# Swapping the operands of the second attention's value product in a decoder layer, with its denominators from VectorE and the first attention's values in token order

## The chip, the cores and the metric

One core of a Trainium2 chip runs the whole layer. The metric is the device time of one execution in microseconds. Three timed runs of the kernel before gave 315.57, 315.95 and 316.18 us; the median is 315.95.

## What is computed

A decoder layer over x (32 sequences, 64 tokens, 128 features) in float32: attention over itself, attention over a context, and a feed-forward part with one expert per sequence, each followed by adding the input and a layer norm. Cut to what the change touches:

```python
# first attention: 16 heads of 64, bias by relative position, no mask
scores = einsum('bhqd,bhkd->bhqk', x @ Wq, x @ Wk) + position_bias
attn = softmax(scores) @ (x @ Wv)
x1 = layernorm(x + attn @ Wo)
# second attention: 16 heads of 8, windows of 32 tokens that also see the window before
q = x1 @ W_q.T + b_q;  k = ctx @ W_k.T + b_k;  v = ctx @ W_v.T + b_v
sim = where(causal & valid & mask, q * 8**-0.5 @ k.T, finfo.min)
x2 = layernorm(x1 + (softmax(sim) @ v) @ W_o.T + b_o)
# feed-forward: each sequence's last token picks one of 8 experts
x3 = layernorm(x2 + 0.3 * (gelu(x2 @ W1[e] + b1[e]) @ W2[e] + b2[e]) @ Wo_ffn + ...)
```

## The kernel before

A tile is two sequences, 128 tokens on the partitions, so there are 16 tiles. Every engine has its own list of instructions, and semaphores alone tie them together. The work is a pipeline over tiles: `step(t)` finishes the first attention of tile t and starts its second, while it does the softmax of the second attention of tile t-1, its output and norm, and the scores and the softmax of the first attention of tile t+1. Steps 0 and 1 stand ahead of a loop, which runs six times over two steps each (tiles 2 to 13, the even one first), and steps 14 and 15 stand behind it. The feed-forward tail follows, with `up`, `gelus`, `down` and `tile`; its first products already run in step 15.

Between its own products a step of TensorE holds fill work for the next pair of tiles, in `unit`: an even step makes the products Y (queries and keys of two heads, `y_unit`, 12 products of 256 columns a pair of units), an odd step makes V (`v_unit`, L1045, three products of 512 columns) and the context's keys (`k_product`, L1081). x is split for this into a high and a low part, `xhi` by ScalarE (L316) and `xlo` by GpSimd (L588). Steps 14 and 15 have no such fill; they hold products of the expert weights (`w2wo`) and the first `up` products.

The order of the second attention in a step: `max2` and `sub2` on VectorE for tile t-1 (L690, L695), `exp2` on ScalarE (L339), eight 128x128 blocks transposed on TensorE in two halves into the banks G (`transposes`, L1027), copied out by ScalarE (`pt2_out`, L343), then `pv2` (L1093). In `pv2` the transposed probabilities are stationary, 64 columns for one of the two sequences b, and `vbd` moves: a block-diagonal pair of heads with 8 value columns and one column of ones for each head, 18 columns. The output has tokens on its partitions and gives the values and the denominators. `out_norm` (L721) adds `corr` from `padding` (L714, for window 0, whose padded keys count) to the denominators, takes 16 reciprocals a row and multiplies. `out_transpose`, `ot_out`, `out_product` and `residual2` (L1101, L349, L1106, L734) bring it to z2, `statistics2` and `variance2` follow, GpSimd takes the power -0.5 (`scale2`, L576), and `norm2` (L750) makes x2s on VectorE. `x2_transpose` (L1110) and `x2t_out` put x2 transposed into place for the feed-forward part; `keep2` keeps a copy.

In the first attention `scores1` (L1066) runs 32 products on the four 64x64 quarters of TensorE, the bank of SC chosen by the half of the rows that it reads (`par`). V holds the keys' tokens of sequence b from the partitions 0 to 63 or 64 to 127 by the heads' parity, so each unit of values is copied out of PSUM in two pieces of 64 rows, by `v_out` (L322) on ScalarE and, for unit 2, by `values2` (L709) on VectorE. q goes from TR through `qs` on VectorE (L863), then follow the scores of the second attention (L1289) and `mask2` (L682). `v_product` (L1084) makes the context values for the next tile in bank G[:, 1], which the output product used before; so it waits for `z2_ok`. The transposes of p1 then go into TR, which `mask2` has to have read.

## Time and profile before

The profiled execution took 316.18 us, and its span, from the first to the last instruction, is 314.4 us.

| | |
|---|---|
| median of three runs | 315.95 us |
| profiled execution, span | 316.18 us, 314.4 us |
| TensorE (matrix products, PE) busy | 281.5 us, 90% |
| VectorE (DVE) busy | 244.3 us, 78% |
| ScalarE (ACT) busy | 206.9 us, 66% |
| GpSimd (POOL) busy | 103.5 us, 33% |
| chain that ended last | PE 61%, issue 11%, DVE 9%, ACT 7% |

A row of a timeline has the start and the length in us, the engine, the line, the operation and its tiles, and in brackets how long the engine stood idle before it and who released it. A fp32 product shows as two records of PE. Ends of PE records are modelled: an instruction that depends on them starts close to the row's end, while the next product can start up to 0.2 us before it. Groups by line have the shapes, the count, the busy time and the mean of one in ns, and the idle time before them.

### The profile page before, as it was taken

What the parts mean: (1) busy time and instruction counts of PE and PEld (TensorE: products, weight loads), DVE (VectorE), ACT (ScalarE), POOL (GpSimd) and SP (SyncE); (2) the same over time, 40 slices, a digit from 0 to 9 for tenths busy, and PEclk for the clock granted to TensorE, in tenths of its full rate; (3) what the DMA queues carried; (4) which work ended last, traced back from release to release, by engine and by line L of the source; (5) the groups of instructions that cost most, each with busy time, mean ns of one, the idle gap of its engine ahead of it and who ended that gap; (6) DMA issues with size and microseconds to landing.
All of it is one profiled execution on the core that took longest, in us unless ns stands there. A gap on an engine that the chain in (4) does not pass through costs nothing.

```text
span 314.4 us, 12069 instructions
## 1 busy us (share of the span) xinstructions
PE 281.5 (90%) x4744; PEld 237.2 (75%) x4744; DVE 244.3 (78%) x679; ACT 206.9 (66%) x439; POOL 103.5 (33%) x170
## 2 busy tenths in 40 slices
PE   8948897999989998998999999999999797989893
PEld 8936786698768886887787778777976685977672
DVE  0647676797889889988989898989898888474873
ACT  3726675585767676777577667667676665798644
POOL 4004122424152425243433343424323224112535
PEclk9987998799999999999999999999999799999998
DMA  7660029000010000001000100010000000531312
GB/s 240 142 169 2 2 61 257 26 4 3 19 36 0 17 14 19 0 17 33 1 0 17 33 0 0 17 33 0 0 17 17 2 2 2 202 138 44 115 57 58
DMA packets 19481, 14.26 MB, mean 45 GB/s; under 512 B 6712, under 2 KB 16960, under 8 KB 19456
## 3 DMA queue, kind: packets, MB, share of 16 engines
q1 hardware_dynamic: 18048, 13.06, 13.8%
q10 hardware_dynamic: 1280, 0.67, 1.0%
q8 instruction: 16, 0.26, 0.3%
q0 software_dynamic: 128, 0.20, 0.2%
q14 instruction: 9, 0.07, 0.1%
HBM read 8.66 MB, written 1.57 MB: 33 GB/s over the span
## 4 chain that ended last, share of the span: by engine, by line
PE 61%; issue 11%; DVE 9%; ACT 7%; SPq 4%; POOL 3%; DMA 2%; DVEq 0%; ACTq 0%; POOLq 0%
PE TR L1254 9%; PE AV L1023 7%; PE AV L1024 5%; PE AV L1025 5%; PE G L1097 4%; PE G L1031 4%; PE AV L1227 3%; PE SC L1076 3%; PE TR L1031 3%; PE TR L1289 3%; ACT V L327 2%; SPq L244 2%; DMA bias<-rel_scratch 2%; DVE mx L692 2%; POOL rs L578 1%
## 5 line engine op out<-in xcount | busy, mean ns | idle before, releaser
L571 POOL TENSOR_TENSOR p<-s,rc 128x512 f32<-128x512 f32 x32 | 33.3, 1043 | 46.8 <-DVE rc L674 46.8
L320 ACT ACTIVATE Y<-AV 128x512 f32<-128x512 f32 x48 | 28.6, 597 | 20.3 <-PE AV L1025 19.1
L1254 PE MATMUL TR<-wo,at 128*64 128x128 f32 x512 | 32.3, 279 | 2.7 <-issue 2.0
L1254 PEld LDWEIGHTS TR<-wo,at 128*64 128x64 f32 x512 | 28.1, 138 | 5.5 <-issue 3.2
L595 POOL TENSOR_TENSOR rs<-ve,half 128x1 f32<-128x1 f32 x16 | 8.8, 550 | 70.8 <-DVE ve L843 70.8
L1023 PE MATMUL AV<-xhi,whi 128*128 128x256 f32 x96 | 30.0, 312 | 0.1
L562 POOL TENSOR_TENSOR kbd<-ktb,headmask 128x256 f32<-128x256 f32 x32 | 18.9, 613 | 32.8 <-DVE s L697 32.8
L327 ACT ACTIVATE V<-AV 64x512 f32<-64x512 f32 x32 | 18.9, 590 | 15.4 <-PE AV L1025 14.8
L650 DVE TENSOR_TENSOR s<-SC,bias 128x512 f32<-128x512 f32 x32 | 20.6, 686 | 9.5 <-DMA bias<-rel_scratch 7.4
L1024 PE MATMUL AV<-xlo,whi 128*128 128x256 f32 x96 | 26.8, 279 | 0.0
L1025 PE MATMUL AV<-xhi,wlo 128*128 128x256 f32 x96 | 26.8, 279 | 0.0
L403 ACT ACTIVATE pt<-TR 128x512 f32<-128x512 f32 x32 | 17.4, 595 | 11.8 <-PE TR L1031 11.8
L337 ACT ACTIVATE s<-s 128x512 f32<-128x512 f32 x32 | 19.2, 639 | 6.9 <-DVE s L662 6.9
L1227 PE MATMUL AV<-pt,V 64*64 64x64 f32 x1024 | 19.2, 224 | 3.7 <-issue 3.7
L1076 PEld LDWEIGHTS SC<-Y 64*64 64x64 f32 x1024 | 17.2, 140 | 6.7 <-issue 6.6
L668 DVE TENSOR_REDUCE sm<-s 128x8 f32<-128x512 f32 x32 | 21.6, 676 | 0.2 <-ACT s L337 0.2
L1227 PEld LDWEIGHTS AV<-pt,V 64*64 64x64 f32 x1024 | 17.1, 138 | 5.9 <-issue 4.7
L1076 PE MATMUL SC<-Y 64*64 64x64 f32 x1024 | 19.4, 227 | 2.1 <-ACT V L327 1.4
L692 DVE TENSOR_REDUCE mx<-s 128x8 f32<-128x512 f32 x32 | 20.4, 679 | 0.9 <-issue 0.8
L1031 PE MATMUL G<-ident,s 128*128 128x128 f32 x128 | 18.9, 282 | 2.2 <-ACT s L341 2.0
L1023 PEld LDWEIGHTS AV<-xhi,whi 128*128 128x128 f32 x96 | 18.1, 188 | 3.6 <-ACT Y L320 2.5
L662 DVE TENSOR_TENSOR s<-s,mx 128x512 f32<-128x512 f32 x32 | 20.6, 682 | 0.1
(196 smaller groups left out, 770.4 us busy)
## 6 DMA issues: line engine op xcount, KB each, us to landing
wsel<-w SPq DMA_DIRECT2D x14, 257.0 KB, 2.3
ctxt<-in_ctxT SPq DMA_DIRECT2D x8, 128.0 KB, 2.3
xk<-in_x SPq DMA_DIRECT2D x8, 128.0 KB, 2.2
w<-in_W SPq DMA_DIRECT2D x1, 1024.0 KB
wsel<-in_W2T SPq DMA_DIRECT2D x1, 1024.0 KB
out_x<-x SPq DMA_DIRECT2D x16, 64.0 KB, 1.5
xt_in<-in_xT SPq DMA_DIRECT2D x7, 128.0 KB, 2.5
w<-in_Wq SPq DMA_DIRECT2D x2, 256.0 KB, 3.7
```

Source lines behind the costliest of these rows:

```text
L320: A(Y[:, :, u, :], y_bank(u).rearrange("p (a t) -> p a t", a=2), ACT.Copy).then_inc(s["y_sb"], 1)
L327: A(V[par * S:(par + 1) * S, u // 2, b, :], bank[b * S:(b + 1) * S, :], ACT.Copy).then_inc(s["v_sb"], 1)
L571: pl.tensor_tensor(p1[:, js, :, :].rearrange("p j b k -> p (j b) k"), s1[:, js, :, :].rearrange("p j b k -> p (j b) k"), rc1[:, js, :].rea ...
L668: v.tensor_reduce(sm1[:, js, :].rearrange("p j b -> p (j b)"), flat(s1[:, js, :, :]), axis=AX, op=ALU.add).then_inc(s["s1_sum"], 1)
L692: v.tensor_reduce(mx2[:, heads(hh)], s2[:, heads(hh), :], axis=AX, op=ALU.max).then_inc(s["s2_mx"], 1)
L1023: mm(out, lhi, rhi, start=True, stop=False)
L1024: mm(out, lhi, rlo, start=False, stop=False)
L1025: return mm(out, llo, rhi, start=False, stop=True)
L1031: last = nc.tensor.transpose(dst[:, hh, j * P:(j + 1) * P], src(4 * hh + j), ident[:, :])
L1076: last = mm(SC[b * S:(b + 1) * S, par, j * S:(j + 1) * S], Y[rows, 0, j, toks], Y[rows, 1, j, toks], start=True, stop=True)
L1227: last = mm(AV[half * S:(half + 1) * S, par, (2 * m + b) * S:(2 * m + b + 1) * S], V[rows, c, b, j * HD:(j + 1) * HD], pt1[rows, j, b * S: ...
L1254: last = mm(TR[b * S:(b + 1) * S, 0, 0:D], at[:, j // 4, j % 4, b, :], wo[:, j, :], start=(j == 0), stop=(j == J - 1))
```

## The change

In `pv2` the operands are swapped: for each of two sequences, four groups g of four heads and the two halves `odd` of a group, 32 columns of `vbd` are stationary and 64 columns of the probabilities move. The output has the 128 features on the partitions and the tokens in the columns, in four groups of 32 partitions. It is thus transposed already; the ones in `vbd` are gone. The denominators come from two sums on VectorE (`sum2`); `recip2` takes the reciprocal of 128 elements a row, each denominator eight times, and `scale_transpose` turns this on TensorE. ScalarE copies pv2's output to SBUF (`pv_out`), and `out_norm` is one product of the two.

`padding` moves to GpSimd except for the last tile. qs (`qs_out`) and x2s (`norm2`) move to ScalarE as scale and bias, for which GpSimd makes `nb2`; the x2s of the last two tiles stay on VectorE. Out_product stands behind the scores of the second attention, residual2 behind the first `mask2`, `sum1` of the first half behind x1.

The values of the first attention are kept in token order: an odd unit of V reads x from token 64 on, for which xT holds 192 columns per tile (the first 64 once more), so the whole 128x512 bank is copied by one instruction, all four units on ScalarE. `scores1` takes its bank by `par ^ b` and orders the quarters 0,1,1,0; the bias is loaded by three DMAs to fit, and `wo` is read by halves swapped for the second sequence.

The diff, cut to what the text speaks of:

```diff
-            for b in range(2):
-                sp.dma_start(bias[b * S:(b + 1) * S, :, :, :].rearrange("p j a k -> p (j a) k"),
-                             bass.AP(scratch.tensor, S - 1, [[NREL - 1, S], [S * NREL, H], [1, S]])
-                             ).then_inc(s["c_bias"], 16)
+            sp.dma_start(bias[0:S, :, :, :].rearrange("p j a k -> p (j a) k"),
+                         bass.AP(scratch.tensor, S - 1, [[NREL - 1, S], [S * NREL, H], [1, S]])
+                         ).then_inc(s["c_bias"], 16)
+            for side in range(2):
+                sp.dma_start(bias[S:P, :, side, :],
+                             bass.AP(scratch.tensor, S - 1 + (1 - side) * S * NREL,
+                                     [[NREL - 1, S], [2 * S * NREL, J], [1, S]])).then_inc(s["c_bias"], 16)
...
             def v_out(q, u, bank):
 
                 act.wait_ge(s["v_ps"], 4 * q + u + 1)
-                par = u % 2
-                for b in range(2):
-                    A(V[par * S:(par + 1) * S, u // 2, b, :], bank[b * S:(b + 1) * S, :], ACT.Copy
-                      ).then_inc(s["v_sb"], 1)
+                A(V[:, u // 2, u % 2, :], bank, ACT.Copy).then_inc(s["v_sb"], 1)
...
-            def ot_out(t):
-                act.wait_ge(s["ot_ps"], t + 1)
-                A(ot[:, :], G[:, 1, 0:P], ACT.Copy).then_inc(s["ot_sb"], 1)
+            def qs_out(t):
+                act.wait_ge(s["q_ps"], t + 1)
+                A(qs[:, :], TR[:, 0, 0:P], ACT.Identity, bias=xbqs[:, 0:1], scale=float(np.float32(XD ** -0.5))
+                  ).then_inc(s["q_ok"], 1)
+
+            def norm2(t):
+                act.wait_ge(s["nb2_ok"], t + 1)
+                need(act, s["x2_keep"], t)
+                need(act, s["x2t_ps"], t)
+                A(x2s[:, :], z2[:, :], ACT.Identity, bias=nb2[:, 0:1], scale=rs2[:, 0:1]).then_inc(s["x2_ok"], 1)
+
+            def pv_out(t):
+                act.wait_ge(s["pv2_ps"], t + 1)
+                A(on[:, :], G[:, 0, 0:P], ACT.Copy).then_inc(s["on_ok"], 1)
...
+                if not isinstance(t, int) or t >= 2:
+                    norm2(t - 2)
...
                         v_out(q + 1, 1, v_bank(1))
+                        v_out(q + 1, 2, v_bank(2))
...
+                qs_out(t)
                 if final:
                     gelus(1)
                 if prev:
-                    ot_out(t - 1)
+                    pv_out(t - 1)
...
                 pl.tensor_tensor(rs2[:, :], ve2[:, :], half[:, :], ALU.pow).then_inc(s["rs2_ok"], 1)
+                if not isinstance(t, int) or t < NT - 2:
+                    pool.wait_ge(s["rs2_ok"], t + 1)
+                    apart(pool, s["wait_apart"])
+                    pl.tensor_scalar(nb2[:, :], mv2[:, 0:1], rs2[:, 0:1], -1.0, ALU.mult, ALU.mult
+                                     ).then_inc(s["nb2_ok"], 1)
+
+            def padding(t):
+
+                pool.wait_ge(s["s2_mx"], 2 * t + 2)
+                need(pool, s["den_ok"], t)
+                apart(pool, s["wait_apart"])
+                pl.tensor_scalar(corr[:, :], mx2[:, :], -NEG, w0flag[:, 0:1], ALU.is_equal, ALU.mult
+                                 ).then_inc(s["corr_ok"], 1)
...
                 key_block(t, c, q)
+                if prev:
+                    padding(t - 1)
...
-                    v.tensor_tensor(vbd[rows, c, :, :, par * VW:par * VW + XD],
-                                    G[rows, 1, 0:D].rearrange("p (b m d) -> p b m d", b=2, m=J),
-                                    xbv[rows, :].rearrange("p (m d) -> p m d", m=J).unsqueeze(1
-                                        ).broadcast_to([S, 2, J, XD]), ALU.add).then_inc(s["vbd_ok"], 1)
-
-            def values2(q, bank):
-                dve.wait_ge(s["v_ps"], 4 * q + 3)
-                for b in range(2):
-                    v.tensor_copy(V[0:S, 1, b, :], bank[b * S:(b + 1) * S, :]).then_inc(s["v2_sb"], 1)
+                    v.tensor_tensor(vbd[rows, c, :, 0:RG:RG - 1, par * XD:(par + 1) * XD],
+                                    G[rows, 1, 0:D].rearrange("p (n m d) -> p n m d", n=2 * RG, m=2),
+                                    xbv[rows, :].rearrange("p (n m d) -> p n m d", n=2 * RG, m=2), ALU.add
+                                    ).then_inc(s["vbd_ok"], 1)
...
+            def sum2(t, hh):
+                dve.wait_ge(s["s2_exp"], 2 * t + hh + 1)
+                v.tensor_reduce(sm2[:, heads(hh)], s2[:, heads(hh), :], axis=AX, op=ALU.add).then_inc(s["s2_sum"], 1)
+
+            def recip2(t):
+
+                dve.wait_ge(s["s2_sum"], 2 * t + 2)
+                dve.wait_ge(s["corr_ok"], t + 1)
+                v.tensor_tensor(den[:, :], sm2[:, :], corr[:, :], ALU.add).then_inc(s["den_ok"], 1)
+                dve.wait_ge(s["den_ok"], t + 1)
+                v.reciprocal(rc2[:, :, :], den[:, :].unsqueeze(2).broadcast_to([P, H, XD])).then_inc(s["rc2_ok"], 1)
+
             def out_norm(t):
-
-                dve.wait_ge(s["pv2_ps"], t + 1)
-                dve.wait_ge(s["corr_ok"], t + 1)
-                o = G[:, 0, 0:H * VW].rearrange("p (h w) -> p h w", h=H)
-                v.tensor_tensor(den[:, :].unsqueeze(2), o[:, :, XD:VW], corr[:, :].unsqueeze(2), ALU.add
-                                ).then_inc(s["den_ok"], 1)
-                dve.wait_ge(s["den_ok"], t + 1)
-                v.reciprocal(rc2[:, :], den[:, :]).then_inc(s["rc2_ok"], 1)
-                dve.wait_ge(s["rc2_ok"], t + 1)
-                v.tensor_tensor(on[:, :, :], o[:, :, 0:XD], rc2[:, :].unsqueeze(2).broadcast_to([P, H, XD]), ALU.mult
-                                ).then_inc(s["on_ok"], 1)
+                dve.wait_ge(s["on_ok"], t + 1)
+                dve.wait_ge(s["rct_ps"], t + 1)
+                v.tensor_tensor(ot[:, :], G[:, 1, 0:P], on[:, :], ALU.mult).then_inc(s["ot_ok"], 1)
 
             def residual2(t, c):
                 dve.wait_ge(s["wox_ps"], t + 1)
                 dve.wait_ge(s["x1b_ok"], t + 1)
+                need(dve, s["x2_ok"], t)
                 v.tensor_tensor(z2[:, :], G[:, 1, 0:D], x1b[:, c, :], ALU.add).then_inc(s["z2_ok"], 1)
...
-                if prev:
-                    padding(t - 1)
                 if final:
                     dve.wait_ge(s["sel_ok"], 1)
                     first = [expert(u) for u in range(4)]
                     max1(t + 1, 1)
                     sub1(t + 1, 0)
                     sub1(t + 1, 1)
+                if prev:
+                    sum2(t - 1, 0)
 
                 dve.wait_ge(s["wo_ps"], t + 1)
                 dve.wait_ge(s["xk_ld"], 16 * (q + 1))
                 v.bn_aggr(mv1[:, :], st1[:, :]).then_inc(s["mv1_ok"], 1)
                 dve.wait_ge(s["mv1_ok"], t + 1)
                 v.tensor_scalar(ve1[:, :], mv1[:, 1:2], EPS, None, ALU.add).then_inc(s["ve1_ok"], 1)
-                if nxt:
-                    sum1(t + 1, 0)
+                if prev:
+                    sum2(t - 1, 1)
                 dve.wait_ge(s["rs1_ok"], t + 1)
                 need(dve, s["x1b_ok"], t)
                 need(dve, s["x1t_ps"], t)
                 v.tensor_scalar(x1[:, :], z1[:, :], mv1[:, 0:1], rs1[:, 0:1], ALU.subtract, ALU.mult
                                 ).then_inc(s["x1_ok"], 1)
+                if prev:
+                    recip2(t - 1)
                 if nxt:
+                    sum1(t + 1, 0)
                     recip1(t + 1, 0)
-                if prev:
-                    out_norm(t - 1)
-                if fill and odd:
-                    values2(q + 1, v_bank(2))
                 if nxt and not fill:
                     route_probs(0)
                     route_index(0)
                     route_onehot(0)
 
-                dve.wait_ge(s["q_ps"], t + 1)
-                v.tensor_scalar(qs[:, :], TR[:, 0, 0:P], xbq[:, 0:1], float(np.float32(XD ** -0.5)), ALU.add, ALU.mult
-                                ).then_inc(s["q_ok"], 1)
                 if nxt:
                     sum1(t + 1, 1)
                 if nxt and not fill:
                 if nxt:
                     recip1(t + 1, 1)
                 if prev:
-                    residual2(t - 1, 1 - c)
+                    out_norm(t - 1)
                 mask2(t, 0)
                 if prev:
-                    statistics2(t - 1)
+                    residual2(t - 1, 1 - c)
                 mask2(t, 1)
                 if prev:
+                    statistics2(t - 1)
                     variance2(t - 1)
                 if nxt:
                     value_block(t + 1, 1 - c)
-                if prev:
+                if final:
                     norm2(t - 1)
 
 
...
-            values2(0, TR[:, 0, :])
...
             def v_unit(q, u, bank):
 
-                toks = slice((u // 2) * P, (u // 2 + 1) * P)
+                c, toks = u // 2, slice((u % 2) * S, (u % 2) * S + P)
                 cols = slice((u % 2) * 512, (u % 2 + 1) * 512)
-                split3(bank, xhi[:, toks], xlo[:, toks], wvhi[:, cols], wvlo[:, cols]).then_inc(s["v_ps"], 1)
+                split3(bank, xhi[:, c, toks], xlo[:, c, toks], wvhi[:, cols], wvlo[:, cols]).then_inc(s["v_ps"], 1)
...
-                        for par in range(2):
+                        for par in (b, 1 - b):
                             rows = slice(par * S, (par + 1) * S)
-                            last = mm(SC[b * S:(b + 1) * S, par, j * S:(j + 1) * S], Y[rows, 0, j, toks],
+                            last = mm(SC[b * S:(b + 1) * S, par ^ b, j * S:(j + 1) * S], Y[rows, 0, j, toks],
...
             def pv2(t, c):
                 pe.wait_ge(s["pt2_sb"], 2 * t + 2)
-                for m in range(J):
-                    for b in range(2):
-                        last = mm(G[b * S:(b + 1) * S, 0, m * 2 * VW:(m + 1) * 2 * VW], pt2[:, m, b * S:(b + 1) * S],
-                                  vbd[:, c, b, m, :], start=True, stop=True)
+                for b in range(2):
+                    for odd in range(2):
+                        for g in range(RG):
+                            last = mm(G[g * 32:(g + 1) * 32, 0, b * S:(b + 1) * S],
+                                      vbd[:, c, RG * b + g, 2 * odd:2 * odd + 2, :].rearrange("p a d -> p (a d)"),
+                                      pt2[:, 2 * g + odd, b * S:(b + 1) * S], start=(odd == 0), stop=(odd == 1))
                 last.then_inc(s["pv2_ps"], 1)
 
-            def out_transpose(t):
-                pe.wait_ge(s["on_ok"], t + 1)
-                nc.tensor.transpose(G[:, 1, 0:P], on[:, :, :].rearrange("p h d -> p (h d)"), ident[:, :]
-                                    ).then_inc(s["ot_ps"], 1)
+            def scale_transpose(t):
+                pe.wait_ge(s["rc2_ok"], t + 1)
+                nc.tensor.transpose(G[:, 1, 0:P], rc2[:, :, :].rearrange("p h d -> p (h d)"), ident[:, :]
+                                    ).then_inc(s["rct_ps"], 1)
 
             def out_product(t):
-                pe.wait_ge(s["ot_sb"], t + 1)
+                pe.wait_ge(s["ot_ok"], t + 1)
                 mm(G[:, 1, 0:D], ot[:, :], xwo[:, :], start=True, stop=True).then_inc(s["wox_ps"], 1)
...
-                            for par in range(2):
-                                rows = slice(par * S, (par + 1) * S)
-                                last = mm(AV[half * S:(half + 1) * S, par, (2 * m + b) * S:(2 * m + b + 1) * S],
-                                          V[rows, c, b, j * HD:(j + 1) * HD], pt1[rows, j, b * S:(b + 1) * S],
+                            for side in range(2):
+                                rows = slice(side * S, (side + 1) * S)
+                                last = mm(AV[half * S:(half + 1) * S, side, (2 * m + b) * S:(2 * m + b + 1) * S],
+                                          V[rows, c, side ^ b, j * HD:(j + 1) * HD], pt1[rows, j, b * S:(b + 1) * S],
...
-                        last = mm(TR[b * S:(b + 1) * S, 0, 0:D], at[:, j // 4, j % 4, b, :], wo[:, j, :],
+                        last = mm(TR[b * S:(b + 1) * S, 0, 0:D], at[:, j // 4, j % 4, b, :], wo[:, 4 * (j // 4 ^ b) + j % 4, :],
...
-                if prev:
-                    out_transpose(t - 1)
                 between(3)
                 if prev:
-                    out_product(t - 1)
+                    scale_transpose(t - 1)
 
                 pe.wait_ge(s["q_ok"], t + 1)
...
                     last.then_inc(s["s2_ps"], 1)
+                if prev:
+                    out_product(t - 1)
...
```

## Rows read from the trace of the kernel before

**Rows 1.** Busy time by stretch: one pass of the loop; duration, then each engine.
```profile
107.95:138.34 30.39, 28.56 (x541) 24.27 (x542) 26.95 (x68) 21.08 (x43) 11.10 (x18) 1.00 0.05 13
```
**Rows 2.** Timeline of TensorE, odd half of that pass.
```profile
118.83 0.50 PE L1023 MATMUL AV<-wvhi,xhi 128*128 128x512 f32 x1 [0.48 <-ACT V L327]
...
120.92 0.45 PE L1289 MATMUL TR<-kbd,qs 32*64 32x256 f32 x4
...
122.51 1.09 PE L1031 MATMUL TR<-ident,p 128*128 128x128 f32 x8 [0.46 <-DVE s L685]
...
124.63 0.33 PE L1112 MATMUL AV<-ident,x2s 128*128 128x128 f32 x1
```
**Rows 3.** Timeline of VectorE, odd half of that pass.
```profile
115.79 0.29 DVE L836 TENSOR_TENSOR z<-TR,xk 128x128 f32<-128x128 f32 x1 [0.57 <-PE TR L1254]
...
117.60 0.35 DVE L849 TENSOR_SCALAR x<-z,mv,rs 128x128 f32<-128x128 f32 x1
...
118.62 1.40 DVE L712 COPY V<-AV 64x512 f32<-64x512 f32 x2
...
121.77 0.69 DVE L685 TENSOR_TENSOR s<-TR,maskadd 128x512 f32<-128x512 f32 x1 [0.22 <-PE SC L1289]
```
**Rows 4.** Timeline of ScalarE, start of the even half.
```profile
127.62 0.62 ACT L341 ACTIVATE s<-s 128x512 f32<-128x512 f32 x1
```
**Rows 5.** Timeline of all engines, step 14 and the start of step 15.
```profile
256.16 0.35 DVE L849 TENSOR_SCALAR x<-z,mv,rs 128x128 f32<-128x128 f32 x1
...
257.19 0.14 DVE L767 TENSOR_REDUCE ls<-pexp 26x1 f32<-26x8 f32 x1
...
260.71 0.67 DVE L685 TENSOR_TENSOR s<-TR,maskadd 128x512 f32<-128x512 f32 x1
...
263.60 0.30 PE L1112 MATMUL AV<-ident,x2s 128*128 128x128 f32 x1 [1.01 <-DVE x2s L754]
```
**Rows 6.** Groups by line, TensorE: shapes, count, busy us and mean ns, idle.
```profile
L1076 PE MATMUL SC<-Y 64*64 64x64 f32 x1024 | 19.4, 227 | 2.1 <-ACT V L327 1.4 <-issue 0.7
...
L1097 PE MATMUL G<-vbd,pt 128*64 128x18 f32 x512 | 17.8, 213 | 0.0
```
**Rows 7.** Groups by line, shapes apart, of VectorE, ScalarE and GpSimd.
```profile
L668 DVE TENSOR_REDUCE sm<-s 128x8 f32<-128x512 f32 x32 | 21.6, 676 | 0.2 <-ACT s L337 0.2
...
L674 DVE RECIPROCAL rc<-sm 128x8 f32<-128x8 f32 x32 | 6.4, 199 | 0.6
L863 DVE TENSOR_SCALAR qs<-TR,xbq 128x128 f32<-128x128 f32 x16 | 5.6, 348 | 7.3 <-PE TR L1269 7.1
...
L729 DVE RECIPROCAL rc<-den 128x16 f32<-128x16 f32 x16 | 4.1, 253 | 0.5
...
L769 DVE RECIPROCAL lr<-ls 4x1 f32<-4x1 f32 x1 | 0.2, 151 | 0.0
...
L327 ACT ACTIVATE V<-AV 64x512 f32<-64x512 f32 x32 | 18.9, 590 | 15.4 <-PE AV L1025 14.8
...
L333 ACT ACTIVATE ktb<-AV,xbk 128x256 f32<-128x256 f32 x7 | 3.3, 473 | 0.2
...
L376 ACT ACTIVATE x<-x,nb,rs 128x128 f32<-128x128 f32 x6 | 3.0, 493 | 4.3 <-POOL nb L608 4.3
...
L608 POOL TENSOR_SCALAR nb<-mv,rs 128x1 f32<-128x1 f32 x6 | 1.6, 265 | 0.6
```
**Rows 8.** Timeline of TensorE, even half of that pass.
```profile
135.66 0.45 PE L1289 MATMUL TR<-kbd,qs 32*64 32x256 f32 x4
```
**Rows 9.** The chain that ended last, ahead of step 0.
```profile
14.73 5.32 DMA bias<-rel_scratch
...
28.69 0.60 ACT V L327
```
**Rows 10.** Timelines of ScalarE and TensorE, step 15.
```profile
272.54 0.92 ACT L384 ACTIVATE ht<-AV,wsel 128x64 f32<-128x64 f32 x4
...
273.95 1.06 PE L1145 MATMUL AV<-x2t,wsel 128*128 128x128 f32 x8
```

83 lines of the change are left out of this document (45 added, 38 removed).

## The prediction

> **What bounds the kernel now.** I read the busy time by stretch first. One pass of the loop (two tiles) takes 30.39 us and TensorE is busy in 28.56 of them, VectorE in 26.95, ScalarE in 21.08 [rows 1]. TensorE is the bound, but VectorE has only 3.4 us to spare per pass. Next the groups by line for prices, then the timelines of both halves of one pass, to find where TensorE stands still and for whom.
>
> In the odd half it waits 0.48 us for ScalarE to empty a bank of values, and about 0.4 ahead of the transposes of p1 at 122.51 [rows 2], which need TR, so the first mask addition of VectorE at 121.77 [rows 3]. The even half has two short waits at its start, for x2s and for the second exponential (from 127.62 [rows 4]), and is packed with products of Y from there. After the loop (tiles 14 and 15) nothing fills TensorE: the chain runs through VectorE, and x2's transpose at 263.60 waits 1.01 us for it [rows 5].
>
> **The change, part by part.** All times are positions in that profiled pass (107.95 to 138.34) or in the last two tiles.
>
> *pv2.* Before: 16 products, 64 stationary columns, 18 moving; 32 records a tile (512 in all [rows 6]), which the chain of work shows in issue for 0.89 us, 27.8 ns apart. After: 16 products, 32 stationary and 64 moving columns. No row has 32-column tiles. scores1, with 64 records of 64 moving columns in 1.09 to 1.16 us (17 to 18 ns each, four tiles side by side), is the nearest [rows 6]: 32 records make 0.55, plus some 0.1 for a first record after a change of tile shape. I take 0.65, a gain of 0.24. Ends: 0.45, and 1.7 us if the four column groups run in turn (16 products at four times scores1's 27 ns per 64-column share). What follows pv2 waits anyway: z1 starts 115.79 and x1 ends 117.95 [rows 3], set by the last product with wo, so x1's transpose, at 118.07 now, can gain under 0.1. In the even half the slack is 0.15. A pv2 anywhere below 0.75 is worth the same.
>
> *Values of the first attention.* ScalarE's copies of 64 rows cost 0.59 each [rows 7], and the same groups show 128 rows by 512 columns at 0.60; two per unit become one, and the pair that VectorE made (118.62, 1.40 us for two [rows 3]) becomes one on ScalarE. The third v product starts at 118.2 instead of 118.83 [rows 2]. V's copy of unit 2 now stands ahead of x1t on ScalarE, but takes the place of the second copy of unit 1, so x1t doesn't move. V is written with rotated tokens: xt is 384 columns instead of 256, some 0.1 us more for xhi and 0.2 for xlo, both hidden behind v and p1 work of the same stage.
>
> *qs on ScalarE.* Identity with a bias took 0.473 for 256 columns [rows 7]; for 128 I estimate 0.37 (between 0.28 and 0.49), as long as on VectorE. In the odd half q ends near 119.3 and qs near 119.8. The transpose and the product with xwo that stood ahead of the scores shrink to one transpose, the product goes behind them. So the scores of the second attention start at about 119.95 instead of 120.92 [rows 2]: the 0.6 of the value copy and 0.37 of the product.
>
> *Denominators.* VectorE gets two sums of 512 elements a tile (0.676 each, 0.6 in a row), and the reciprocal goes from 16 to 128 elements. 1, 8 and 16 elements take 151, 199 and 253 ns [rows 7], so 6.8 ns an element: 128 take 1.02 us. A price as for other 128-column operations (0.35) is the lower end. Off VectorE go qs (0.35 [rows 7]), norm2 (a form like x1's, 0.35 [rows 3]), padding (16 elements, some 0.2) and, in odd halves, the 1.40. Per pass the sums add 2.4, the reciprocals 1.5, and 3.3 leave: VectorE ends near 27.6 of 30.4. What counts is its order. From x1 at 117.60: den, reciprocal until 119.04, then sum1 and reciprocal twice (0.84 each by the starts), out_norm at 120.7, mask2 at 120.9. The scores would have allowed 120.75. Still 0.9 earlier than 121.77.
>
> *residual2 behind mask2.* The product of values and context for the next tile (v_product) needs z2, which is now made after the first mask addition: 120.9 + 0.61 + 0.28, then v_product 0.38; transposes of p1 at 122.2 instead of 122.51. TensorE idles about 0.85 between. Most of the 0.97 is gone here.
>
> *norm2 over GpSimd and ScalarE.* ve2 is at 123.1. rs2 0.55, nb2 0.27 [rows 7], then ScalarE 0.49 by L376 [rows 7] behind pt1's copies, with hand-overs: x2s at 124.65, so x2's transpose at 124.7, against 124.63 [rows 2]. Products of Y, their copies and the second exponential hang on it. The exponential gains 0.2 only, since VectorE's subtraction is no longer late while the copy of Y still stands ahead of it [rows 4]. Net of the odd half and this junction: 0.2.
>
> *Even half.* wo -0.2, x1's transpose -0.35 (it waits 0.1 for x1), scores -0.6 from 135.66 [rows 8], since qs now queues behind two copies of Y on ScalarE. VectorE gets to out_norm at 135.7 (x1 24.7 us into the pass, den, 1.02, two sums with reciprocals), ready at 136.05; out_product sits in TensorE's queue ahead of Y's units 6 and 7, so 0.32 us of standing still plus 0.25 for the product moved here. The pass ends 0.04 earlier. Six passes: **-0.2 us**.
>
> *Ahead of the loop.* The second copy of the start's last unit of values, 0.60 us from 28.69, stands on the chain of work that ended last, ahead of scores1 [rows 9]: that copy goes, **-0.6**. The bias comes by three DMAs instead of two, and its landing (5.32 us from 14.73) holds the chain [rows 9]; one issue more is 0.43 to 0.65 in SyncE's list, the bytes are the same: **+0.3** (between -0.1 and +0.7). Tile 1 gains 0.9 until its scores, as above, and keeps **-0.2**.
>
> *Tile 14.* No products cover VectorE. From x1 (256.16) to mask2 (260.71) lie 4.55 us now, with the routing from 257.19 [rows 5]. After: den and reciprocal 1.4 with x1, sum1 and reciprocal 0.85, routing 2.25, sum, b2 and reciprocal 0.9, out_norm 0.23: 5.6, mask2 at 261.8, +1.1. residual2 and v_product behind it put p1's transposes at 263.1; then ve2 263.85, rs2, nb2, norm2 behind pt1's copies: x2's transpose at 265.5 instead of 263.60 [rows 5], and the products w2wo, the exponentials and wo follow it: **+1.9**.
>
> *Tile 15.* qs_out stands ahead of gelus(1) on ScalarE. That one starts at 272.54 now; qs needs q, from 273.34, so it starts near 274.1, and up(3), at 273.95 [rows 10], needs its bank: scores +0.87, less 0.24 for pv2. Then residual2 and the variance behind the masks: +0.37. Together **+1.0**. Behind it ScalarE's queue sets the pace, and sums and reciprocal fit into 3 us of idle VectorE: 0.
>
> *Sum* against the profiled execution, 316.18 us (span 314.4 and 1.8 around it): -0.6 + 0.3 - 0.2 - 0.2 + 1.9 + 1.0 = +2.2, so 318.4. The median of the runs is 0.23 below that execution: **318.1**.
>
> **Rivals.**
> (A) VectorE's queue doesn't hold: the wide reciprocal costs 0.35, or the sums hide. Then out_norm is ready when TensorE gets there: 0.32 in the even half and 0.1 in the odd one, 0.4 per pass, -2.5 over six, and -0.8 in tile 14. +2.2 - 3.3 = -1.1: about 314.9, and down to 313 if TensorE's other waits also close. For it: VectorE has slack by the windows [rows 1]. Against: three row prices lie on one line [rows 7].
> (B) scores1 gets slower. It now writes one PSUM bank from two groups of rows at a time, where each bank had one. If those two run in turn, 1.09 becomes 2.2 for 15 tiles: +16, 334. It decides from 0.1 us a tile. For it: every product of the trace keeps one bank per row group, so nothing shows it free. Against: the two write different partitions. The Trainium skill, TensorEngine Tiling (Array Packing), section Restrictions and Gotchas, says that different row tiles cannot access the same PSUM bank at once; by it the time would be this rival's, against the forecast's 1.09 unchanged. No run here shows it.
> (C) The four column groups of pv2 don't overlap: 1.7 instead of 0.65, 0.95 beyond the slack on 13 tiles, +12: 330. Against: eight groups of the second attention's scores (32 rows by 64 columns) do overlap; but none has four streams through the same rows.
> (D) The last tiles cost less than worked out, since their order has slack that I don't see: within 0.6 of now.
>
> **How the numbers follow.** Forecast 0.50 (315 to 320.5: of it slower 0.38, same 0.08, faster 0.04), A 0.28 (faster 0.25, same 0.03), B 0.07, C 0.07, D 0.08 (same 0.05, faster 0.03). A measurement of this kernel can tell 0.2%, 0.6 us, from no change. Faster 0.32, same 0.16, slower 0.52. The range leaves out B, C and the ends of A: 313.4 to 322.0. The forecast's own is 315 to 320.5.
>
> **What would show it.** A loop pass of 30.2 to 30.5 us; pv2 0.55 to 0.75 us; TensorE idle ahead of v_product in odd halves (0.85) and ahead of out_product in even ones (0.3), released by VectorE; no wait for V's copy; the wide reciprocal near 1.02; x2's transpose in tile 15 some 1.9 us later than its surroundings. It is wrong if a pass takes under 30.0 us (A), or if scores1 leaves 1.1 to 1.2 us (B).

## The result and the profile after

| | before | after |
|---|---|---|
| median of 20 runs each | 314.69 us | 318.47 us |
| ratio, 95% interval | | 1.0141 (1.0105 to 1.0176) |
| profiled execution, span | 316.18, 314.4 us | 317.85, 316.0 us |
| chain that ended last: PE, issue, DVE, POOL | 61%, 11%, 9%, 3% | 31%, 29%, 19%, 10% |

The changed kernel is slower. The medians differ by 1.2%; the ratio is 1.4%, since it and all ratios below compare only the fast executions, those within 1.5% of the fastest of their kernel. The line of busy times of its page:

```profile
PE 279.9 (89%) x4744; PEld 228.7 (72%) x4744; DVE 256.3 (81%) x651; ACT 203.6 (64%) x453; POOL 118.1 (37%) x197
```

TensorE has slightly less to do (281.5 us before), VectorE and GpSimd 12 and 14.6 us more. Where the time went is best read by stretch. The marks are the first scores of tile 1, the transposes of p1 ahead of steps 2, 14 and 15 of the first attention, and the scores of the second attention in tile 15. The columns are the stretch, its length, the busy time of PE, PEld, DVE, ACT and POOL, the granted clock as a share of 2.4 GHz, and the DMAs. The kernel before:

```profile
0.00:29.42 29.42, 22.23 (x192) 19.17 (x193) 13.98 (x28) 14.95 (x26) 5.49 (x14) 0.88 0.54 147
29.42:61.78 32.36, 28.62 (x495) 24.11 (x496) 21.04 (x49) 18.61 (x36) 9.18 (x13) 0.89 0.30 84
61.78:244.07 182.29, 171.36 (x3240) 145.60 (x3241) 161.65 (x410) 126.21 (x252) 66.55 (x102) 1.00 0.05 13
244.07:261.52 17.45, 15.02 (x269) 12.74 (x270) 14.79 (x49) 10.74 (x20) 4.95 (x8) 0.90 0.01 2
261.52:275.16 13.64, 12.49 (x196) 11.17 (x196) 8.15 (x27) 9.57 (x26) 3.36 (x7) 1.00 0.32 118
275.16:314.40 39.24, 31.81 (x354) 24.38 (x353) 24.74 (x121) 26.82 (x82) 14.02 (x27) 0.96 0.25 83
```

The changed kernel:

```profile
0.00:27.21 27.21, 21.64 (x192) 18.95 (x193) 12.85 (x27) 13.92 (x24) 5.21 (x12) 0.94 0.61 165
27.21:57.78 30.57, 25.84 (x495) 21.36 (x496) 21.18 (x46) 17.95 (x36) 10.32 (x16) 1.00 0.33 91
57.78:239.90 182.12, 171.16 (x3244) 139.90 (x3240) 169.59 (x385) 123.26 (x263) 78.56 (x126) 1.00 0.05 15
239.90:259.41 19.51, 13.92 (x273) 11.12 (x270) 17.01 (x48) 11.48 (x22) 5.86 (x10) 0.94 0.01 2
259.41:276.72 17.31, 14.99 (x195) 13.21 (x193) 8.65 (x24) 10.75 (x29) 4.22 (x8) 0.77 0.30 112
276.72:316.00 39.28, 32.35 (x356) 24.18 (x355) 27.04 (x124) 26.21 (x81) 13.98 (x27) 0.99 0.22 74
```

Four things are to be seen. The six passes of the loop take the same time (182.29 and 182.12 us). The time is lost in the last two tiles: +2.06 in tile 14, +3.67 in tile 15, where TensorE's clock was granted at 0.77. Behind them nothing changes. And the first two stretches are shorter by 2.2 and 1.8 us, but with them the clock differs (0.88 and 0.89 against 0.94 and 1.00): in these two executions TensorE ran part of the start at its lower level of 1.2 GHz, for longer in the kernel before. So the profiled pair (+1.67 us) shows less than the medians (+3.78).

An equal loop doesn't mean that nothing happened in it. The waits of TensorE in the six passes, before (those for other engines; who waited and for whom: us in total, times, the longest):

```profile
PE AV L1023 <- ACT V L327: 2.9, 6, 0.5
PE TR L1031 <- DVE s L685: 2.5, 6, 0.5
PE G L1031 <- ACT s L341: 1.4, 5, 0.3
```

and after:

```profile
PE AV L1147 <- ACT x2s L359: 2.4, 6, 0.5
PE G L1121 <- DVE z L767: 2.3, 6, 0.4
PE TR L1300 <- DVE x L881: 1.2, 6, 0.2
```

Three waits are gone or nearly so and three others came: for the copy of the values, the first mask and the second exponential before; for x2s, z2 and x1 after. The odd half of a pass that starts at 104.52, on TensorE:

```profile
114.63 0.49 PE L1056 MATMUL AV<-wvhi,xhi 128*128 128x512 f32 x1
...
116.36 0.61 PE L1321 MATMUL TR<-kbd,qs 32*64 32x256 f32 x5
...
118.23 0.45 PE L1121 MATMUL G<-xwv,ctxt 128*64 128x64 f32 x8 [0.39 <-DVE z L767]
118.84 1.09 PE L1064 MATMUL TR<-ident,p 128*128 128x128 f32 x8 [0.15 <-DVE s L713]
...
121.35 0.33 PE L1147 MATMUL AV<-ident,x2s 128*128 128x128 f32 x1 [0.33 <-ACT x2s L359]
```

and on VectorE:

```profile
114.61 0.95 DVE L756 RECIPROCAL rc<-den 128x128 f32<-128x128 f32 x1
...
117.23 0.69 DVE L713 TENSOR_TENSOR s<-TR,maskadd 128x512 f32<-128x512 f32 x1
117.88 0.29 DVE L767 TENSOR_TENSOR z<-G,x1b 128x128 f32<-128x128 f32 x1
```

The third product of values no longer waits (0.48 in [rows 2]). Counted from the transposes of p1 with which the pass starts (104.52 here, 107.88 before), the mask addition stands at 12.71 us, 13.89 before [rows 3]. But residual2 comes behind it, and v_product waits for that, so p1's next transposes are only 0.31 us earlier (14.32 against 14.63 [rows 2]). Then x2's transpose waits 0.33 us for x2s. Prices of the operations, by line:

```profile
L1109 PE MATMUL SC<-Y 64*64 64x64 f32 x1024 | 18.6, 221 | 1.5 <-ACT V L329 0.8 <-issue 0.7
L1131 PE MATMUL G<-pt,vbd 128*32 128x64 f32 x512 | 10.5, 222 | 0.0
```

scores1 costs what it did (19.4 us in the group of [rows 6]); pv2 fell from 17.8 to 10.5 us of busy time.

### The profile page after: what moved, and what is told of

It is laid out like the page before. It is cut to its first block, busy times and chain, and to the rows that moved or that the text cites. A ratio compares the mean times of both kernels' runs of the same rounds, so it can differ in the third digit from the quotient of the medians.

```text
span 316.0 us, 12149 instructions
## 1 busy us (share of the span) xinstructions
PE 279.9 (89%) x4744; PEld 228.7 (72%) x4744; DVE 256.3 (81%) x651; ACT 203.6 (64%) x453; POOL 118.1 (37%) x197
## 4 chain that ended last, share of the span: by engine, by line
PE 31%; issue 29%; DVE 19%; POOL 10%; ACT 4%; DMA 4%; POOLq 1%; SPq 1%; ACTq 0%; DVEq 0%
PE AV L1056 3%; DVE sm L696 3%; DVE mx L722 3%; POOL kbd L575 3%; POOL rs L623 3%; DMA rel_scratch<-rel 3%; DVE rc L756 2%; PE AV L1057 2%; PE AV L1058 2%; PE G L1143 2%; DVE s L727 2%; PE TR L1180 2%; DVE s L713 2%; PE TR L1288 2%; POOL corr L603 1%
## 5 line engine op out<-in xcount | busy, mean ns | idle before, releaser
L324 ACT ACTIVATE Y<-AV 128x512 f32<-128x512 f32 x48 | 28.3, 597 | 20.7 <-PE AV L1058 19.1
L727 DVE TENSOR_TENSOR s<-s,mx 128x512 f32<-128x512 f32 x32 | 23.2, 764 | 0.0
L1261 PE MATMUL AV<-pt,V 64*64 64x64 f32 x1024 | 19.4, 227 | 3.1 <-issue 2.5
L748 DVE TENSOR_REDUCE sm<-s 128x8 f32<-128x512 f32 x32 | 21.6, 677 | 0.0
L329 ACT ACTIVATE V<-AV 128x512 f32<-128x512 f32 x23 | 13.7, 596 | 12.1 <-PE AV L1058 11.4
L684 DVE TENSOR_REDUCE mx<-s 128x8 f32<-128x512 f32 x32 | 20.5, 680 | 0.5
L722 DVE TENSOR_REDUCE mx<-s 128x8 f32<-128x512 f32 x32 | 20.5, 681 | 0.5
L690 DVE TENSOR_TENSOR s<-s,mx 128x512 f32<-128x512 f32 x32 | 20.6, 682 | 0.1
L1109 PEld LDWEIGHTS SC<-Y 64*64 64x64 f32 x1024 | 16.4, 134 | 5.8 <-issue 5.7
L696 DVE TENSOR_REDUCE sm<-s 128x8 f32<-128x512 f32 x32 | 20.3, 634 | 0.0
```

The lines of the kernel that those rows point to most:

```text
L324: A(Y[:, :, u, :], y_bank(u).rearrange("p (a t) -> p a t", a=2), ACT.Copy).then_inc(s["y_sb"], 1)
L696: v.tensor_reduce(sm1[:, js, :].rearrange("p j b -> p (j b)"), flat(s1[:, js, :, :]), axis=AX, op=ALU.add).then_inc(s["s1_sum"], 1)
L722: v.tensor_reduce(mx2[:, heads(hh)], s2[:, heads(hh), :], axis=AX, op=ALU.max).then_inc(s["s2_mx"], 1)
L727: v.tensor_tensor(s2[:, heads(hh), :], s2[:, heads(hh), :], wide2(mx2, hh), ALU.subtract).then_inc(s["s2_sub"], 1)
L748: v.tensor_reduce(sm2[:, heads(hh)], s2[:, heads(hh), :], axis=AX, op=ALU.add).then_inc(s["s2_sum"], 1)
L1261: last = mm(AV[half * S:(half + 1) * S, side, (2 * m + b) * S:(2 * m + b + 1) * S], V[rows, c, side ^ b, j * HD:(j + 1) * HD], pt1[rows, j ...
```

## The experiments

Twelve kernels were run. Ratios are to the kernel before, with 95% intervals; L numbers are those of the kernel run. The loop's figure is the time of six passes from the profile (182.29 before, 182.12 after), read between the same two transposes of p1, at a granted clock of 0.99 or 1.00. It repeats well: four kernels with the changed kernel's loop, three of them with other last tiles or shorter sums, lie between 182.12 and 182.23.

**1. The routing of step 14 behind the context values.** The question was whether the last tiles lose their time to VectorE's queue.

```diff
-                if nxt and not fill:
-                    route_probs(0)
-                    route_index(0)
-                    route_onehot(0)
...
                     value_block(t + 1, 1 - c)
+                if nxt and not fill:
+                    route_probs(0)
+                    route_index(0)
+                    route_onehot(0)
```

> The changed kernel with one thing moved: in step 14 VectorE does the routing (probabilities, index, one-hot) behind the context values of tile 15 instead of ahead of the first softmax's second sum, so out_norm, the masks and residual2 come 2.3 us earlier. Nothing is left out. Theory T (the order of VectorE's queue in step 14 makes TensorE stand 2.32 us ahead of out_product, and the granted clock falls to the lower level behind that stop): the stop goes, out_product near 255.4 instead of 257.61, the eight transposes of p1 take about 1.1 us and not 1.97, and the run is 2.5 to 5 us faster than the changed kernel, that is about level with the kernel before (ratio to it 0.998 to 1.007). Rival R1 (step 14 hangs on x2s over GpSimd and ScalarE or on the second softmax, which the routing would now delay): the gain is under 1 us, ratio 1.011 to 1.016. Rival R2 (the end hangs on the choice of experts, which now comes some 4 us later): as slow or slower than the changed kernel. One pass of the loop stays at 30.3 us in every case.

Measured: 316.11 us, ratio 1.0050 (1.0016 to 1.0083), 2.4 us below the changed kernel's median. The two tiles:

```profile
241.87:258.62 16.75, 13.30 (x273) 10.72 (x269) 14.56 (x36) 11.48 (x22) 5.82 (x10) 1.00 0.01 2
258.62:274.68 16.06, 12.11 (x198) 10.45 (x194) 10.53 (x36) 10.82 (x29) 3.78 (x8) 1.00 0.35 131
```

Theory T holds for tile 14 (19.51 to 16.75). What is given up in turn shows in tile 15: VectorE's subtraction for the second exponential now stands behind the routing, and TensorE waits 0.99 us for the exponential. In tile 15 the clock stayed at 1.00, and 2.4 us over the kernel before are left.

**2. The reciprocal of 16 elements and a copy.** This tests rival A of the prediction, in which the wide reciprocal's price decides.

```diff
-                v.reciprocal(rc2[:, :, :], den[:, :].unsqueeze(2).broadcast_to([P, H, XD])).then_inc(s["rc2_ok"], 1)
+                v.reciprocal(rc16[:, :], den[:, :]).then_inc(s["rc16_ok"], 1)
+                dve.wait_ge(s["rc16_ok"], t + 1)
+                v.tensor_copy(rc2[:, :, :], rc16[:, :].unsqueeze(2).broadcast_to([P, H, XD])).then_inc(s["rc2_ok"], 1)
```

> The changed kernel with the reciprocal of the second attention's denominators made of 16 elements and then copied out to 128 columns, instead of one reciprocal of 128 elements. Nothing is left out. Before, 16 elements took 0.25 us, now 128 take 0.95; a copy to 128 columns should take 0.2 to 0.3, so VectorE gets 0.45 to 0.5 us back in each tile. Theory T (VectorE's queue from x1 to the masks sets the odd half and tile 14, the even half waits for TensorE): the wait ahead of v_product in odd halves keeps its 0.39 us but all of it comes 0.2 to 0.45 earlier, where the scores allow; a pass goes from 30.32 to 30.0 to 30.2, some 1 to 2 us over six, and tile 14 gains 0.5: 1.5 to 3 us faster than the changed kernel, ratio to the kernel before 1.004 to 1.010. Rival A as in the prediction (the queue decides in both halves): a pass under 29.95, 3 us or more. Rival N (VectorE has slack wherever the reciprocal stands, the scores of TensorE set the masks): a pass stays at 30.3 and the total within 1 us of the changed kernel.

Measured: 318.51 us, ratio 1.0088 (1.0046 to 1.0129), the loop 181.79.

```profile
L757 DVE RECIPROCAL rc<-den 128x16 f32<-128x16 f32 x12 | 3.0, 253 | 0.4
L759 DVE COPY rc<-rc 128x128 f32<-128x128 f32 x12 | 2.7, 226 | 0.4
```

VectorE got 4.35 us back in the loop (165.24 busy, 169.59 after), but the loop only 0.33. There rival N is right, and theory T and rival A both fell. The ratio alone would lie in theory T's range; the medians (318.51 and 318.47) show no gain over the changed kernel.

**3. The values' part alone.** The kernel before with V in token order, whole copies, the banks of scores1 and the bias by three DMAs.

```diff
-                par = u % 2
-                for b in range(2):
-                    A(V[par * S:(par + 1) * S, u // 2, b, :], bank[b * S:(b + 1) * S, :], ACT.Copy
-                      ).then_inc(s["v_sb"], 1)
+                A(V[:, u // 2, u % 2, :], bank, ACT.Copy).then_inc(s["v_sb"], 1)
...
-                if fill and odd:
-                    values2(q + 1, v_bank(2))
```

> The kernel before with the first attention's part of the change alone: x in three half tiles, V written with rotated tokens by one copy of 128 rows per unit, the bank of scores1 chosen so that the copies are whole, the bias by three DMAs. The second attention is that of the kernel before. Nothing is left out. Theory T (the start gained 2.2 us from it; in odd halves the 0.48 us ahead of the third product of values goes, and VectorE loses its 1.40 us pair): scores1 of tile 1 starts about 2 us earlier than the 29.42 of before; a pass goes from 30.39 to 29.9 to 30.2 since VectorE comes earlier to the masks; tiles 14 and 15 as before; together 3 to 5 us faster than the kernel before, ratio 0.984 to 0.991. Rival B as in the prediction (scores1 slower, since two row groups write one bank): scores1 leaves 1.1 us, slower than before. Rival S (the loop's gain is given back, since the waits ahead of x2's transpose or the second softmax take its place): a pass at 30.3 to 30.4 and only the start's 2 us, ratio 0.993 to 0.996.

Measured: 311.65 us, ratio 0.9812 (0.9745 to 0.9879). The kernel before had a median of 314.79 beside it, so the gain is 1.0% by the medians and 1.9% by the ratio. It beats both kernels and was the fastest of all. The loop, and TensorE's waits for other engines in it:

```profile
61.48:240.16 178.68, 170.99 (x3240) 144.82 (x3241) 153.16 (x398) 118.05 (x239) 67.90 (x102) 1.00 0.05 15
```

```profile
PE TR L1026 <- DVE s L688: 3.0, 6, 0.5
PE G L1026 <- ACT s L342: 1.4, 5, 0.3
```

The wait for V (2.9 us before) is gone and little took its place (the first mask's went from 2.5 to 3.0): -3.61 us in six passes. Rivals B and S fell. A pass is 29.78, somewhat under theory T's 29.9 to 30.2, and scores1 of tile 1 starts 1.14 us earlier where it hoped for 2. At the start the chain of work shows one copy less: from the first bias addition (19.53, L653) to scores1 of tile 1 (28.28) it is 8.75 us, where the kernel before has 20.08 to 29.42, 9.34. So 0.59 of the start is the copy, as priced. The two stretches of the last tiles are 17.21 and 13.63 (17.45 and 13.64 before).

**4. norm2 back on VectorE.**

```diff
-                if not isinstance(t, int) or t >= 2:
-                    norm2(t - 2)
...
-                if final:
+                if prev:
                     norm2(t - 1)
```

> The changed kernel with the second normalisation (norm2) back on VectorE at the end of its step, as in the kernel before; GpSimd's negated product nb2 and ScalarE's norm2 go. Nothing is left out. Theory T (the way over GpSimd and ScalarE is longer than over VectorE: in the loop TensorE waits 0.4 us a pass for x2s ahead of x2's transpose, and 1.59 and 1.16 us in steps 14 and 15): x2s comes 0.3 to 0.5 us earlier, the wait in the loop goes, a pass at 30.0 to 30.2; together 1 to 3 us faster than the changed kernel, ratio to the kernel before 1.004 to 1.011. Rival V (VectorE has no room: the 0.35 us land in front of the next step's sums and push x1 or the masks): a pass stays at 30.3 or grows, ratio 1.012 to 1.020.

Measured: 317.66 us, ratio 1.0090 (1.0055 to 1.0125); the loop 182.91, 0.8 us longer. The ratio lies in theory T's range, but not for its reason. In the loop rival V is right: the wait for x2s (2.4 us) went, and x1's grew from 1.2 to 4.7. The last two tiles took 18.31 and 14.97 at a clock of 1.00, and there TensorE stood as long as in the changed kernel ahead of the output product. Run 4:

```profile
260.27 0.49 PE L1134 MATMUL G<-xwo,ot 128*128 128x128 f32 x2 [2.32 <-DVE ot L754]
...
261.53 1.09 PE L1055 MATMUL TR<-ident,p 128*128 128x128 f32 x8
```

The eight transposes of p1 behind the stop took 1.09 us. In the changed kernel, behind the same stop, they took 1.97, which is the lower level of the clock (a granted 0.50 from 257.60 to 262.50):

```profile
257.61 0.80 PE L1143 MATMUL G<-xwo,ot 128*128 128x128 f32 x2 [2.32 <-DVE ot L761]
...
259.41 1.97 PE L1064 MATMUL TR<-ident,p 128*128 128x128 f32 x8
```

So the stop alone doesn't bring the clock down, as the expectation of the first experiment had it. Whether the lower level is met there differs from run to run; what decides it was not settled.

**5. gelus(1) ahead of qs_out in the last step**, on top of the first experiment.

```diff
-                qs_out(t)
                 if final:
                     gelus(1)
+                qs_out(t)
```

> The kernel of the run with the routing moved, and beside it one line exchanged: in the last step ScalarE does gelus(1) ahead of qs_out, not behind it. Nothing is left out. Theory T (TensorE's 1.15 us ahead of up(3) in step 15 come from gelus(1) queued behind qs_out, which waits for q): that wait goes, the scores of tile 15 start 16.06 - 1.1 = 15.0 us after the transposes of p1 and not 16.06, and the run is about 1 us faster than with the routing moved alone; ratio to the kernel before 0.999 to 1.004. Rival R (qs then comes late by the 0.92 us of the gelus, and the scores wait for it): the wait moves from up(3) to the scores and the time stays, ratio 1.003 to 1.007.

Measured: 315.00 us, ratio 1.0007 (0.9967 to 1.0046). Tile 15's stretch is 14.86 instead of 16.06: the 1.15 us ahead of up(3) were the queue's order, as predicted. With two changes of order in the last tiles the changed kernel is level with the one before. The two tiles take 31.61 us at a clock of 1.00 (16.75 and 14.86), 33.94 in run 7 below, which has the changed kernel's order at the same clock. So 2.3 us are the order itself.

**6. residual2 ahead of the mask again.**

```diff
+                if prev:
+                    residual2(t - 1, 1 - c)
                 mask2(t, 0)
-                if prev:
-                    residual2(t - 1, 1 - c)
```

> The changed kernel with residual2 ahead of the first mask addition again, and the statistics between the two masks, as in the kernel before; all else as changed. Nothing is left out. In the changed kernel v_product waits 0.38 us for z2 in each odd half of the loop, 2.3 us in six passes, and again in tiles 14 and 15. Theory T (that wait is the price of the order): it shrinks to nothing and the wait of the transposes of p1 for the mask grows to 0.2 at most; a pass goes from 30.3 to 30.0 to 30.15, the run 1 to 2.5 us faster than the changed kernel, ratio to before 1.005 to 1.011. Rival M (residual2 has to wait for the product that now runs behind the scores, so the mask addition is late by as much): the idle time only changes its name to the mask's, a pass at 30.25 to 30.4, ratio 1.012 to 1.016.

Measured: 324.49 us, ratio 1.0286 (1.0239 to 1.0332), the loop 185.25. Theory T fell, and rival M has the kind right but was too mild. VectorE's rows show why:

```profile
121.55 0.29 DVE L767 TENSOR_TENSOR z<-G,x1b 128x128 f32<-128x128 f32 x1 [0.58 <-PE G L1144]
121.76 0.68 DVE L713 TENSOR_TENSOR s<-TR,maskadd 128x512 f32<-128x512 f32 x1
```

The output product stands behind the scores, residual2 waits for the product, and both masks stand behind residual2. v_product still waits 0.38 us for z2, the second mask ends later, and with it x2s (its wait grows from 2.4 to 3.7 us in the loop). Of these two orders the one in the change suits its operations better.

**7. Sums over 2 of 64 elements.** This leaves out most of the work of the sums, so the denominators are not the full ones.

```diff
-                v.tensor_reduce(sm2[:, heads(hh)], s2[:, heads(hh), :], axis=AX, op=ALU.add).then_inc(s["s2_sum"], 1)
+                v.tensor_reduce(sm2[:, heads(hh)], s2[:, heads(hh), 0:2], axis=AX, op=ALU.add).then_inc(s["s2_sum"], 1)
```

> The changed kernel with each sum of the second softmax taken over 2 of the 64 elements of a row, so the denominators are not the full ones: what is left out is most of the work that the change gives VectorE (0.68 us a sum, 1.2 to 1.35 us a tile). Theory T (the loop is held by a few chains in a row, x2s over GpSimd and ScalarE, z2 behind the mask, x1; VectorE's amount matters little): x2s's 0.40 us a pass and z2's 0.38 stay, only x1's 0.2 goes; a pass at 29.95 to 30.2, the run 0.5 to 2.5 us faster than the changed kernel. Rival A (VectorE's load is what the change costs): all three waits go, a pass at 29.8 or less, as in the run with the values alone (29.78), 3 us or more faster.

Measured: 318.81 us, ratio 1.0123 (1.0068 to 1.0177), level with the changed kernel.

```profile
61.12:243.30 182.18, 171.19 (x3244) 139.83 (x3241) 157.70 (x385) 123.41 (x263) 78.52 (x126) 1.00 0.05 15
243.30:262.25 18.95, 13.36 (x272) 10.71 (x270) 15.70 (x47) 11.49 (x22) 5.88 (x10) 1.00 0.01 2
262.25:277.24 14.99, 12.11 (x197) 10.48 (x193) 8.10 (x25) 10.63 (x29) 4.31 (x8) 1.00 0.34 125
```

12 us less of VectorE in the loop (157.70 against 169.59) are worth nothing, and even x1's 1.2 us stay. Rival A is refuted, theory T was right on x2s and z2 and hoped for too much from x1. These three rows serve below as well: they have the changed kernel's order at the full clock.

**8. qs on ScalarE, on top of the values alone.**

```diff
+            def qs_out(t):
+                act.wait_ge(s["q_ps"], t + 1)
+                A(qs[:, :], TR[:, 0, 0:P], ACT.Identity, bias=xbqs[:, 0:1], scale=float(np.float32(XD ** -0.5))
+                  ).then_inc(s["q_ok"], 1)
...
                 if final:
                     gelus(1)
+                qs_out(t)
                 if prev:
                     ot_out(t - 1)
...
-                v.tensor_scalar(qs[:, :], TR[:, 0, 0:P], xbq[:, 0:1], float(np.float32(XD ** -0.5)), ALU.add, ALU.mult
-                                ).then_inc(s["q_ok"], 1)
```

> The kernel with the values' part alone, and beside it qs moved from VectorE to ScalarE (behind gelus(1) in the last step), the scores still behind the output product. Nothing is left out. VectorE had it at 118.43 with 0.91 us of idle before it and came 0.35 us early to the mask, so in odd halves nothing depends on it; in even halves ScalarE has it behind copies of Y. Theory T (qs is worth nothing by itself, 0 to 0.3 us a pass lost in the even half by ScalarE's queue): a pass 29.75 to 30.05, the run 0 to 1.5 us slower than the values alone, ratio to before 0.981 to 0.990. Rival G (VectorE freed of 0.35 us a tile gives time back at x1 or the masks): a pass 29.5 to 29.7, 0.5 to 1.5 us faster than the values alone.

Measured: 312.33 us, ratio 0.9920 (0.9877 to 0.9963).

```profile
61.12:242.27 181.15, 172.64 (x3241) 144.87 (x3241) 150.17 (x386) 121.23 (x251) 67.69 (x102) 1.00 0.05 15
242.27:258.59 16.32, 13.34 (x270) 11.18 (x270) 14.45 (x48) 11.00 (x21) 4.96 (x8) 1.00 0.01 2
```

The loop lost 2.47 us, 0.41 a pass, somewhat more than theory T's 0.3. ScalarE's timeline in the even half:

```profile
132.66 1.20 ACT L325 ACTIVATE Y<-AV 128x512 f32<-128x512 f32 x2
133.75 0.36 ACT L353 ACTIVATE qs<-TR,xbqs 128x128 f32<-128x128 f32 x1
134.00 0.28 ACT L358 ACTIVATE ot<-G 128x128 f32<-128x128 f32 x1
```

qs comes behind two copies of Y, and the output's copy behind qs. The scores start 1.69 us behind q's product instead of 1.44. That is 0.25 a pass, in the even half (16.00 us against 15.75 with the values alone); the other 0.15 are in the odd one (14.20 against 14.05).

**9. qs back on VectorE in the changed kernel.**

```diff
-                qs_out(t)
...
+                dve.wait_ge(s["q_ps"], t + 1)
+                v.tensor_scalar(qs[:, :], TR[:, 0, 0:P], xbq[:, 0:1], float(np.float32(XD ** -0.5)), ALU.add, ALU.mult
+                                ).then_inc(s["q_ok"], 1)
                 if nxt:
                     sum1(t + 1, 1)
```

> The changed kernel with qs back on VectorE, between the first softmax's reciprocal of one half and the sum of the other, as in the kernel before; ScalarE's qs_out goes. Nothing is left out. The run with the values and qs on ScalarE had a loop of 181.15 us for six passes against 178.68 without that move. Theory T (qs on ScalarE is what the second attention's part mostly costs in the loop, by its place between the copies of Y and the output's): 1.5 to 2.5 us come back over six passes (30.32 to 29.9 to 30.1 a pass), and in tile 15 the wait for gelus(1) goes, 1.1 us; in tile 14 the scores' qs stands behind the routing on VectorE, +0.3; together 2 to 3.5 us faster than the changed kernel, ratio to before 1.002 to 1.008. Rival V (VectorE's queue is now the longer way to qs, behind the wide reciprocal): the waits for x1, x2s and z2 stay and qs adds its own, a pass at 30.3 or more, and only tile 15 gains, ratio 1.008 to 1.013.

Measured: 323.32 us, ratio 1.0235 (1.0182 to 1.0288), the loop 186.25. Theory T fell; rival V is right and was too mild:

```profile
PE G L1118 <- DVE z L761: 3.3, 6, 0.7
...
PE TR L1318 <- DVE qs L888: 2.1, 6, 0.4
```

qs stands behind the wide reciprocal and a sum, the scores wait for it, and the mask and z2 follow. The same move of qs to ScalarE costs 2.47 us with the old second attention and saves 4.13 (186.25 to 182.12) with the new one. The wide reciprocal is the likely reason, and run 10, with qs on VectorE behind the narrow one, speaks for it; but the two kernels differ in more than that.

**10. The core of the second attention's part.** The edits of runs 1, 2, 4 and 9 together, so no diff of its own is shown.

> The changed kernel with its three reroutings undone and the two remedies in: qs and norm2 back on VectorE, the reciprocal of 16 elements with a copy to 128 columns, the routing of step 14 behind the context values. What is left of the second attention's change is the product in 32-column tiles, the denominators from VectorE's sums, and the order of scores, output product and residual2. Nothing is left out. Theory T (that core is nearly neutral): a pass at 29.8 to 30.1, tiles 14 and 15 within 1 us of the kernel before; the run within 0.5 to 2.5 us of the run with the values alone, ratio to before 0.984 to 0.995. Rival V (the sums stay as VectorE's load and norm2 and qs on top fill it: 29.3 of 30 us): x1 and the masks come late, a pass at 30.3 to 30.6, ratio 1.000 to 1.006.

Measured: 314.81 us, ratio 0.9987 (0.9951 to 1.0023), the loop 181.91. The ratio is just above theory T's range and just below rival V's: 3.2 us above the values alone in the loop, though qs, norm2 and the reciprocal are back. This profile and the next were taken of executions 3 to 4 us above their medians, with a low clock in tile 15, so only their stretches at 1.00 are used. One more is of use here: tile 14 takes 16.10 us, against 18.95 in run 7, so its loss is gone.

**11. qs one place earlier on ScalarE**, in the kernel of run 8.

```diff
                 unit_out(1)
-                unit_out(2)
+                qs_out(t)
+                unit_out(2)
                 if final:
                     gelus(1)
-                qs_out(t)
```

> The kernel with the values' part and qs on ScalarE, and in it qs one place further forward in ScalarE's queue, ahead of the third copy of Y or of values. Nothing is left out. Theory T (what qs on ScalarE costs in the even half is its place behind two copies of Y): qs starts at once with q, 0.3 us earlier, the scores 0.2 us earlier, a pass goes from 30.2 back to 29.85 to 30.1, 0.5 to 1.5 us faster than with qs behind the copies. Rival Y (the copy of Y that now waits behind q's product holds a bank of TensorE): the loss is the same or larger, a pass at 30.2 to 30.6.

Measured: 316.39 us, ratio 1.0004 (0.9961 to 1.0048), the loop 182.43, 1.28 longer than with qs behind the copies. Rival Y is right: the loss is larger. TensorE now waits for the output's copy, which didn't stand in run 8's list of waits:

```profile
PE G L1110 <- ACT ot L358: 1.6, 6, 0.3
```

**12. The second attention's part alone**, with V, its copies and the bias as before. The diff is the reverse of run 3's.

> The second attention's part of the change alone: the first attention's values, their copies, the bias by two DMAs and the banks of scores1 are those of the kernel before. With the kernel before, the values alone and the whole change it completes a square of four. Nothing is left out. Theory T (the values' part gains 3.6 us in the loop and 0.6 ahead of it whatever stands beside it, and the second attention's part costs 3.4 in the loop and 4 or more in the last tiles): six passes take 182.3 + 3.4 = 185.7 us, scores1 of tile 1 starts 9.3 us behind the landing of the bias as before, and the run is 3.5 to 5 us slower than the changed kernel, ratio to before 1.024 to 1.031. Rival I (the two parts get in each other's way: most of the second attention's cost in the loop comes only with the values in token order): a pass at 30.4 to 30.6, ratio 1.010 to 1.018.

Measured: 336.09 us, ratio 1.0734 (1.0668 to 1.0800).

```profile
62.00:257.62 195.62, 173.68 (x3242) 140.71 (x3240) 178.28 (x396) 132.01 (x275) 76.75 (x125) 0.99 0.04 12
```

Both theories fell. The loop is not 185.7 but 195.62 us. TensorE's longest wait in it, and VectorE's rows in an odd half:

```profile
PE AV L1120 <- DVE V L739: 8.9, 6, 1.5
```

```profile
121.91 0.95 DVE L758 RECIPROCAL rc<-den 128x128 f32<-128x128 f32 x1
...
123.56 1.40 DVE L739 COPY V<-AV 64x512 f32<-64x512 f32 x2
```

VectorE's pair of copies, which the product of keys waits for, has come behind the wide reciprocal and behind a sum and a reciprocal of the first softmax: it starts 2.11 us behind x1, where the kernel before has 1.02. TensorE stands 1.48 us for it in every odd half. These 8.9 us are the largest part of the 13.3 that the loop is longer; waits for ScalarE's copies of V (3.7) and for z2 (3.7) come beside them. The square of four for the loop is thus: before 182.29, values 178.68, second attention 195.62, both 182.12.

## Why the prediction was right, and where it was off

The time, 318.47, lies 0.4 us from the 318.1 predicted, and slower was the likeliest sign. That it is so close is partly luck. The sum started from a median of 315.95 for the kernel before, which came out at 314.69 over 20 executions: the difference is +3.8 us where +2.2 was worked out, and the two errors nearly cancel. The steps in turn:

*pv2.* 0.65 us taken, 0.65 measured as 32 records in the timelines. Right; rival C is refuted. (Its 1.7 us don't follow from scores1's rows: 17 to 18 ns a record with four tiles side by side make 2.2 to 2.3 us for 32 records in turn. Both are far from 0.65.) As said, it is worth little: x1 was next.

*Values.* The third product at once behind the transpose of x1, no wait for V, whole copies at 0.60: right. Run 3 shows what the step is worth by itself, 3.6 us in the loop.

*scores1.* 18.6 us for all of its 1,024 records in the group, 19.4 before. Rival B is refuted. The Trainium skill, TensorEngine Tiling (Array Packing), Restrictions and Gotchas, says that different row tiles cannot access the same PSUM bank simultaneously. Here the two row groups write one bank on disjoint partitions, and no row shows them slower; the measurement decides for this case. Whether two of them were in the bank at the same moment the rows don't tell.

*Wide reciprocal.* 1.02 worked out from the price per element, 0.95 measured.

*The odd half*, counted from the transposes of p1 that start the pass (107.88 and 104.52). mask2 at 13.02 us worked out, 12.71 measured; p1's next transposes at 14.32 and 14.32; x2's transpose at 16.82 and 16.83. Each hand-over came in the order described. The idle time was mis-sized: 0.85 us between the scores and p1's transposes worked out, 0.54 measured (0.39 for z2, 0.15 for the mask).

*The even half.* The 0.32 us of TensorE standing still ahead of the output product aren't there. VectorE was ready 27.95 us into the pass, 28.17 worked out, and the scores started at 27.39 instead of 27.18: x1's transpose waited 0.21 instead of 0.1 and qs queued behind the copies of Y. So the wait closed from both sides, 0.2 us each. The pass measured 30.32 (30.35 worked out), the six -0.17 (-0.2).

*What bounds the loop.* Here the account was right in its sum and wrong in one of its reasons. Rival A priced a cheap reciprocal at 0.4 us a pass; run 2, which takes half of its time away, gives 0.055. And 12 us less of VectorE give nothing (run 7). VectorE was put at 27.6 us a pass and took 28.3 (169.59 in six); 0.4 of the difference are the slower subtractions of the last section. The loss against the values alone, 3.44 us in six passes, is not VectorE's amount but the order of small steps between engines; 2.47 us appear with qs on ScalarE alone (run 8), but they can't be taken off the 3.44 as a share: run 10 puts qs, norm2 and the narrow reciprocal back and recovers 0.2. How the loss divides among qs, x2s, z2 and x1 wasn't settled.

*Ahead of the loop.* -0.6 for the copy: 0.59 measured by run 3. +0.3 for the third DMA of the bias couldn't be seen: with three DMAs the first bias addition started at 19.45 in the changed kernel and at 21.54 in run 1, with two at 20.08 before and 20.81 in run 12. The rest of the 2.2 us that the profiled start is shorter is this landing (0.6) and the clock: the last products of values took 0.23 us each at the upper level where the kernel before has 0.43.

*Tile 14.* From x1 to mask2 5.6 us worked out, 5.73 measured (251.75 to 257.48), with the routing in between; the wait of 2.32 us ahead of the output product is its other face. The +1.9 reached from this x1 to x2's transpose in step 15: 7.44 us before (256.16 to 263.60), 9.34 worked out. The changed kernel has 10.79 (251.75 to 262.54), run 7, at the full clock, 9.80 (255.14 to 264.94):

```profile
264.94 0.30 PE L1147 MATMUL AV<-ident,x2s 128*128 128x128 f32 x1 [1.59 <-ACT x2s L359]
```

So the term was +2.4 at the full clock and +3.3 in the profile: there ScalarE's x2s also stood behind the copies of p1's transposes, which ran at the lower level. And ahead of x1 the sum had no term. With x2s over GpSimd and ScalarE TensorE stands 1.6 us ahead of x2's transpose in step 14 too, 1.0 before, and x1 comes 11.84 us into the stretch in run 7, 11.21 in run 8 with the old second attention, both at 1.00. The kernel before has 12.09, but at a clock of 0.86, which hides this 0.6 in the pair of profiles. With norm2 back on VectorE (run 4) the stretch takes 18.31 instead of 18.95.

*Tile 15.* From x2's transpose to the scores +1.0 worked out; 11.56 us before (263.60 to 275.16), 12.30 in run 7 (264.94 to 277.24), so +0.7 at the full clock. The mechanism is right, gelus(1) behind qs_out: run 5 takes 1.2 us back. The changed kernel's profile has 14.18 (262.54 to 276.72), +2.6.

*The clock in the last tiles.* **This is the term that was mis-sized**: the sum took TensorE's clock there as given. The two stretches take 36.82 us in the changed kernel's profile (19.51 and 17.31) and 33.94 at 1.00 in run 7, so 2.9 us go with the lower clock. In the profiles +2.9 was worked out and +5.7 measured. At the full clock it is +3.7: 0.6 ahead of x1, 2.4 and 0.7. The medians' +3.8 is 1.6 above the sum; these 0.8 and a share of the clock's 2.9 are enough for it, but how often the other executions met the lower clock here was not profiled.

*Behind tile 15.* 0 worked out, 0.04 measured.

## What to carry to other kernels

When a change has two parts, what they are worth can't be added up: here the same four parts of a square gave 182.3, 178.7, 195.6 and 182.1 us. Follow one pass in order on every queue, with all the edits in it, and then run each part alone, since a change that loses may hold a part that gains (here 1.0% by the medians, 1.9% by the ratio) and another that gives it back. An engine's busy time doesn't tell what relieving it is worth, even at 170 of 182 us: ask what stands ahead of the one result that TensorE waits for. And look at the steps without filling work, such as the last tiles, on their own: with two exchanged orders there (runs 1 and 5) the changed kernel was level with the one before.

## What was not expected of the hardware

VectorE's subtraction of the second maximum and GpSimd's keeping of x2 slow each other down where they meet. In the changed kernel's loop and in run 4's (columns as in the groups above):

```profile
L727 DVE TENSOR_TENSOR s<-s,mx 128x512 f32<-128x512 f32 x24 | 17.8, 784 | 0.0
```

```profile
L720 DVE TENSOR_TENSOR s<-s,mx 128x512 f32<-128x512 f32 x24 | 15.4, 682 | 0.0
```

In the changed kernel x2s is ready 2.45 us behind the start of p1's transposes (1.67 in run 4), so GpSimd's copy (L609, at 121.49) falls on the subtractions (121.31): it takes 0.76 us instead of 0.40, and the pair of them 1.49 instead of 1.28. The Trainium skill, SBUF — State Buffer, section SBUF: two separate sides, says that VectorE with two SBUF inputs and a GpSimd instruction that reads SBUF take a shared port pair in turn, for a whole instruction; the trace agrees in that both get longer. Moving work from VectorE to a chain over GpSimd can thus cost VectorE time; here it was 2.4 us in the loop. As run 7's loop didn't gain from 12 us less of VectorE, it is not likely to have cost TensorE anything.

TensorE's clock was not a function of the program alone. Behind the same stop of 2.32 us the transposes of p1 took 1.97 us in the changed kernel and 1.09 in run 4, and among the 20 executions of the changed kernel the fastest, 315.63 us, had a mean granted clock of 0.997 and the slowest, 321.33, one of 0.966. Differences of 1 or 2 us between two profiles are read only after the clocks of the stretches have been compared.
